# One block for load, norm, edge ranking and placement; norm scaling and early masks on ScalarE

### What is the reference?

```python
edge_index = jnp.stack([src, dst])          # 106250 edges, 6250 nodes
xn = _layernorm(x, axis=-1)                 # (x - m) / sqrt(v + 1e-05), x is 6250 x 256
x = x + _L0_gnn_ref(xn, edge_index, W1, b1, W2, b2, W3, b3, Wfc, bfc) \
      + _L0_mix_ref(xn[None], W_qkv, W_out, b_out)[0]
x = x + _L0_ffn_ref(_layernorm(x, axis=-1)[None], gamma, beta, Wr, br, W1, b1, W2, b2)[0]
# _gcn_conv: h = x @ W; msg = h[col] * dinv[row] * dinv[col]; out = segment_sum(msg, row) + b
```

### What was edited?

The three functions' parts for each engine are called from the one block of `place`; `load` and `rank_edges` no longer have blocks of their own. The order on each engine is as follows.

- VectorE: pads and edge keys, then the constants of the ranking (the four memsets that stood at the head of the second block, now ahead of the statistics, with the sum of two bias rows, which waits for all weights), then the row statistics, then the ranking. It no longer scales the rows; it makes `shift` = -mean * rstd.
- ScalarE: after the weight loads and the edge keys it makes the masks of six pairs (EARLY_PAIRS is 6, AHEAD is 3), then the square root, and then for each pair the scaling of the next pair's two tiles, the two `keep` copies of this pair, and the mask of the pair three ahead.
- GpSimd: its iota and presets follow its constants directly; the scatters start once the spots are known and the slots are cleared, ahead of the tables that VectorE makes after them.
- TensorE: a turn of tile t waits until t+1 tiles are scaled.

```diff
-            with dve.Fori(0, TILES // 7) as q:
-                for i in range(7):
-                    t = bass.ds(q * 7 + i, 1)
-                    dve.tensor_scalar(k.acc[:, t, 0:D], k.acc[:, t, 0:D], k.mean[:, t], k.rstd[:, t],
-                                      ALU.subtract, ALU.mult).then_inc(s_done, 1)
-            dve.wait_ge(s_done, TILES)
+        dve.scalar_tensor_tensor(out=k.shift, in0=k.mean[:, :], scalar=-1.0, in1=k.rstd[:, :], op0=ALU.mult, op1=ALU.mult
+                                 ).then_inc(s_var, 1)
...
+    loading, ranking = load(k, a), rank_edges(k)
     placing = Placing(k)
...
     with nc.Block() as block:
         @block.scalar
         def _(act):
+            loading.scalar(act)
+            ranking.scalar(act)
+            act.wait_ge(ranking.s_start, PAIRS)
+            act.wait_ge(ranking.s_empty, 16)
+            act.wait_ge(k.s_spotted, 4)
             act.activation(placing.numbers, k.iota[:, :], ACT.Copy).then_inc(placing.s_deg, 1)
...
         @block.tensor
         def _(pe):
+            ranking.tensor(pe)
+            pe.wait_ge(k.s_spotted, 1)
+            pe.wait_ge(k.context.s_negated, 2)
...
         @block.vector
         def _(dve):
+            loading.vector(dve)
+            ranking.constants(dve)
+            loading.statistics(dve)
+            ranking.vector(dve)
...
         @block.gpsimd
         def _(pool):
+            loading.gpsimd(pool)
+            ranking.gpsimd(pool)
+            pool.wait_ge(ranking.s_empty, 16)
+            pool.wait_ge(k.s_spotted, 1)
             placing.scatter(pool)
...
+    def constants(dve):
+
+        dve.memset(k.slot_dst[:, :].bitcast(F32), 0.0).then_inc(s_zero, 1)
+        dve.memset(zeros, 0.0).then_inc(s_link, 1)
+        dve.memset(zrow, 0.0).then_inc(s_link, 1)
+        dve.memset(packs, 0.0).then_inc(s_link, 1)
+        dve.wait_ge(k.s_w, k.weights)
+        dve.tensor_tensor(k.rb[:, :], k.rb[:, :], k.bfc[:, :], ALU.add).then_inc(s_link, 1)
+        n[0] = 4
...
         link(dve.scalar_tensor_tensor(out=high, in0=part, scalar=float(SLOTS), in1=chunk, op0=ALU.mult, op1=ALU.add))
         link(dve.tensor_copy(spot, high))
+        dve.sem_inc(k.s_spotted, 1)
...
-            act.wait_ge(context.s_preset, 6)
-            distance(0)
-            for q in range(PAIRS):
-                if q < PAIRS - 1:
-                    distance(q + 1)
-                find(q)
-                for t in range(2 * q, min(2 * q + 2, TILES)):
-                    context.keep(act, t)
-            context.negate(act)
+        def scale(t):
+            one = k.acc[:, t, 0:D]
+            act.activation(one, one, ACT.Identity, scale=k.rstd[:, t:t + 1], bias=k.shift[:, t:t + 1]).then_inc(k.s_normed, 1)
+        act.wait_ge(context.s_preset, 6)
+        act.wait_ge(k.s_const, 3)
+        act.wait_ge(k.s_key, 13)
+        distance(0)
+        for q in range(EARLY_PAIRS):
+            distance(q + 1)
+            find(q)
+        k.deviation(act)
+        act.wait_ge(k.s_var, 8)
+        for t in context.pair(0):
+            scale(t)
+        for q in range(PAIRS):
+            for t in context.pair(q + 1):
+                scale(t)
+            for t in context.pair(q):
+                context.keep(act, t)
+            if EARLY_PAIRS <= q + AHEAD < PAIRS:
+                if q + AHEAD < PAIRS - 1:
+                    distance(q + AHEAD + 1)
+                find(q + AHEAD)
+        context.negate(act)
...
+            for t in context.pair(q):
+                pe.wait_ge(k.s_normed, t + 1)
+                context.turn(pe, t)
```

More of the change, by code:

```diff
@@ L111, in allocate @@
     k.own = sb("own", [P, TILES])
+    k.shift = k.own[:, :]
     k.stats = sb("stats", [P, TILES, 6])
@@ new lines, in load, with sync @@
+    sem = k.sem
+    k.s_w, k.weights = sem("w_loaded"), 16 * 13
+    s_x, s_e, s_pad = sem("x_loaded"), sem("e_loaded"), sem("pad_zeroed")
+    s_key, s_stats, s_var, s_sqrt, k.s_normed = (sem(f"norm_{x}") for x in ("edge_keys", "stats", "var", "sqrt", "done"))
+    k.s_key, k.s_var = s_key, s_var
+    sm = k.small
+    def sync(sp):
+        for edge, name in ((k.edge[7], "src"), (k.edge[8], "dst")):
+            sp.dma_start(edge.bitcast(I32)[:, 0:FULL], a[name][0:EP * FULL].rearrange("(p c) -> p c", c=FULL)
+                         ).then_inc(s_e, 16)
+        sp.wait_ge(s_pad, 3)
+        for edge, name in ((k.edge[7], "src"), (k.edge[8], "dst")):
+            sp.dma_start(edge.bitcast(I32)[0:REST, FULL:FULL + 1], a[name][EP * FULL:EDGES].rearrange("(p c) -> p c", c=1)
+                         ).then_inc(s_e, 16)
+        for q in range(XPARTS):
+            at, end = x_part(q)
+            sp.dma_start(k.acc[:, at:end, 0:D], a["x"][at * P:end * P, :].rearrange("(t p) d -> p t d", p=P)
+                         ).then_inc(k.rows_moved[q], 16)
+        sp.dma_start(k.acc[0:LAST, TILES - 1, 0:D], a["x"][(TILES - 1) * P:NODES, :]).then_inc(s_x, 16)
+        sp.wait_ge(s_x, 16)
@@ new lines, in scalar, with get @@
+    def scalar(act):
+        def get(to, of):
+            act.dma_start(to, of).then_inc(k.s_w, 16)
+        get(k.Wqkv[:, :, :, :], a["L0_mix_W_qkv"].rearrange("(k p) (c n) -> p k c n", p=P, c=3))
+        get(k.Wout[:, :], a["L0_mix_W_out"])
+        rows = [(k.bias[0], "L0_gnn_b1"), (k.bias[1], "L0_gnn_b2"), (k.bias[2], "L0_gnn_b3"),
+                (k.rb, "L0_mix_b_out"), (k.bfc, "L0_gnn_bfc"), (k.br, "L0_ffn_br")]
+        for to, name in rows:
+            n = a[name].shape[0]
+            get(to[:, :], a[name].rearrange("(a n) -> a n", a=1).to_broadcast([P, n]))
+        get(k.Wr[:, :, :], a["L0_ffn_Wr"].rearrange("(k p) n -> p k n", p=P))
+        for to, name in ((k.gamma, "L0_ffn_gamma"), (k.beta, "L0_ffn_beta")):
+            for c in range(KD):
+                get(to[:, c:c + 1], a[name][c * P:(c + 1) * P].rearrange("(p n) -> p n", n=1))
+        assert k.weights == 16 * (7 + len(rows))
@@ new lines, in deviation, with gpsimd @@
+    def deviation(act):
+        act.wait_ge(s_var, 6)
+        act.activation(k.rstd[:, :], sm[:, 4, :], ACT.Sqrt, bias=k.eps[:, 0:1], scale=1.0 / D).then_inc(s_sqrt, 1)
+    k.deviation = deviation
+    def gpsimd(pool):
+        pool.memset(k.ident[:, :], 0.0).then_inc(k.s_const, 1)
+        pool.memset(k.lower[:, :], 1.0).then_inc(k.s_const, 1)
+        pool.memset(k.ones[:, :], 1.0)
+        pool.memset(k.eps[:, 0:1], EPS)
+        pool.memset(k.eps[:, 1:2], EPS * EPS)
+        for row in (k.iota16, k.iota):
+            pool.iota(row[:, :], pattern=[[1, row.shape[1]]], base=0, channel_multiplier=0,
+                      allow_small_or_imprecise_dtypes=True)
+        pool.wait_ge(k.s_const, 2)
+        pool.affine_select(out=k.ident[:, :], in_=k.ident[:, :], compare_op=ALU.not_equal, fill=1.0, base=0,
+                           pattern=[[-1, P]], channel_multiplier=1)
+        pool.affine_select(out=k.lower[:, :], in_=k.lower[:, :], compare_op=ALU.is_gt, fill=0.0, base=0,
+                           pattern=[[1, P]], channel_multiplier=-1).then_inc(k.s_const, 1)
@@ new lines, in vector, with link @@
+    def vector(dve):
+        dve.memset(k.acc[:, TILES - 1, 0:D], 0.0).then_inc(s_pad, 1)
+        dve.memset(k.edge[7].bitcast(I32)[:, FULL:EC], NO_TILE * P).then_inc(s_pad, 1)
+        dve.memset(k.edge[8].bitcast(I32)[:, FULL:EC], 0).then_inc(s_pad, 1)
+        hi, lo, key = k.edge[10], k.edge[11], k.slot_row[:, 0:EC]
+        equal, packed = k.edge[1], k.edge[6].bitcast(I32)
+        val = k.edge[2]
+        src, dst, tmp = (k.edge[i].bitcast(I32) for i in (7, 8, 9))
+        keyed = [0]
+        def link(ins):
+            keyed[0] += 1
+            ins.then_inc(s_key, 1)
+            dve.wait_ge(s_key, keyed[0])
+        dve.wait_ge(s_e, 64)
+        link(dve.tensor_scalar(tmp, src, SHIFT, None, ALU.logical_shift_right))
+        link(dve.tensor_copy(hi, tmp))
+        link(dve.tensor_tensor(equal, src, dst, ALU.is_equal))
+        link(dve.scalar_tensor_tensor(out=hi, in0=equal, scalar=float(LOOP), in1=hi, op0=ALU.mult, op1=ALU.add))
+        link(dve.tensor_scalar(tmp, tmp, 1, None, ALU.bitwise_and))
+        link(dve.tensor_copy(equal, tmp))
+        link(dve.scalar_tensor_tensor(out=key, in0=hi, scalar=2.0, in1=equal, op0=ALU.mult, op1=ALU.subtract))
+        link(dve.tensor_scalar(tmp, src, P - 1, None, ALU.bitwise_and))
+        link(dve.tensor_copy(lo, tmp))
+        link(dve.tensor_scalar(tmp, dst, 8, None, ALU.logical_shift_left))
+        link(dve.tensor_copy(val, tmp))
+        link(dve.scalar_tensor_tensor(out=val, in0=val, scalar=1.0, in1=lo, op0=ALU.add, op1=ALU.add))
+        link(dve.tensor_copy(packed, val))
@@ new lines, in statistics @@
+    def statistics(dve):
+        for t in range(TILES):
+            for q in range(XPARTS):
+                if t == x_part(q)[0]:
+                    dve.wait_ge(k.rows_moved[q], 16)
+            if t == TILES - 1:
+                dve.wait_ge(s_x, 16)
+            dve.bn_stats(k.stats[:, t, :], k.acc[:, t, 0:D]).then_inc(s_stats, 1)
```

(218 more changed lines are left out.)

290 lines of the change are left out of this document (2 added, 288 removed).

### Where does the old version spend its time?

How to read it: one execution, slowest core, us unless ns; L and a number is a source line. 1 busy time by engine, 2 the same in 40 slices (tenths; PEclk the granted TensorE clock), 3 DMA queues, 4 the chain that set the end, 5 groups by cost and what they waited for, 6 DMA issues and landing times. The chain is left out here.

```text
span 4500.2 us, 75353 instructions
## 1 busy us (share of the span) xinstructions
PE 3740.8 (83%) x12655; PEld 1899.3 (42%) x12656; DVE 2736.6 (61%) x5270; ACT 2117.0 (47%) x5763; POOL 3006.9 (67%) x3107
## 2 busy tenths in 40 slices
PE   3676998878778777799999999789999998679993
PEld 1354444444444444233333333233434444356662
DVE  8798888444444444466666666466666666554445
ACT  2266998444444444344444444345454544323221
POOL 1377776777777777577777777577777777444441
PEclk9788999799999999999999999999999999889997
DMA  2001001444444444577777777577777787611115
GB/s 83 0 2 58 0 1 33 122 132 128 131 130 130 132 127 131 167 219 220 221 221 218 221 218 222 172 217 222 221 220 221 221 257 220 192 57 61 60 58 191
DMA packets 274236, 658.90 MB, mean 146 GB/s; under 512 B 62155, under 2 KB 116362, under 8 KB 274156
## 3 DMA queue, kind: packets, MB, share of 16 engines
q0 software_dynamic: 191264, 556.55, 42.2%
q1 hardware_dynamic: 72096, 90.33, 5.9%
q10 hardware_dynamic: 10796, 11.14, 0.7%
HBM read 592.93 MB, written 65.78 MB: 146 GB/s over the span
## 5 line engine op out<-in xcount | busy, mean ns | idle before, releaser
L1339 POOL DMA_INDIRECT sb_work<-feats,sb_index x2424 | 2323.5, 959 | 811.5 <-issue 670.8
L1425 PE MATMUL bank<-sb_work 128*128 128x512 f32 (+1 forms) x4848 | 2089.4, 551 | 297.1 <-DMA sb_work<-feats,sb_index 250.7
L1364 DVE TENSOR_TENSOR sb_acc<-sb_acc,bank 128x512 f32 (+1 forms) x2424 | 1447.7, 597 | 1098.0 <-PE bank L1425 736.7
L1425 PEld LDWEIGHTS bank<-sb_work 128*128 128x128 f32 x4848 | 844.7, 195 | 1353.1 <-DVE sb_acc L1364 642.7
L1472 ACT ACTIVATE sb_work<-sb_iota,sb_slot_row 128x128 f32<-128x128 f32 x2424 | 769.9, 388 | 271.4 <-PE bank L1425 261.4
L1456 ACT ACTIVATE sb_index<-sb_slot_dst 128x8 int32 (+1 forms) x306 | 61.1, 202 | 1072.9 <-PE bank L1425 1062.9
L886 POOL DMA_INDIRECT slots<-sb_work x410 | 405.9, 990 | 130.0 <-issue 121.9
L1159 PE MATMUL bank<-sb_wts,sb_stage 128*128 128x512 f32 (+1 forms) x1176 | 451.2, 527 | 2.2 <-ACT sb_stage L1128 2.2
L1475 ACT ACTIVATE sb_work<-sb_work,sb_ones 128x512 f32<-128x512 f32 x606 | 437.3, 722 | 19.7
L855 PE MATMUL bank<-sb_work 128*128 128x440 f16 x1700 | 331.6, 351 | 25.5 <-DVE sb_work L822 13.1
L1159 PEld LDWEIGHTS bank<-sb_wts,sb_stage 128*128 128x128 f32 x1176 | 226.3, 193 | 203.1 <-issue 188.8
(11 more groups left out here) (294 smaller groups left out, 3024.5 us busy)
## 6 DMA issues: line engine op xcount, KB each, us to landing
sb_work<-feats,sb_index POOLq DMA_INDIRECT x2424, 3.6
feats<-sb_acc SPq DMA_DIRECT2D x98, 256.0 KB, 3.7
sb_work<-results SPq DMA_DIRECT2D x6, 1792.0 KB, 16.6
slots<-sb_work POOLq DMA_INDIRECT x410, 2.1
feats<-sb_acc SPq DMA_DIRECT2D x1, 6272.0 KB, 22.6
resid<-sb_mixing SPq DMA_DIRECT2D x49, 128.0 KB, 1.9
sb_stage<-resid SPq DMA_DIRECT2D x49, 128.0 KB, 3.5
y_rows<-sb_wts SPq DMA_DIRECT2D x49, 128.0 KB, 3.4
```

The lines of the kernel that those rows point to most:

```text
L1339: pool.indirect_dma_start(out=self.ring[:, s, 0:self.width], out_offset=None, in_=k.feats[self.layer][:, :], in_offset=bass.IndirectOffset ...
L1364: dve.tensor_tensor(k.acc[:, bass.ds(t, 1), 0:self.width], k.acc[:, bass.ds(t, 1), 0:self.width], k.bank[j % self.BANKS][:, 0:self.width]. ...
L1425: pe.matmul(k.bank[j % self.BANKS][:, 0:self.width], self.hot[:, j, :], self.ring[:, j, 0:self.width], start=True, stop=True).then_inc(sel ...
```

### What were the times without the change?

| what | us |
|---|---|
| median of three launches | 4506.63 (4504.83 to 4509.47) |
| the profiled launch | 4501.89 |
| span of its profile | 4500.2 |

### Did it help?

New time over old: 0.9914, so faster.

The changed kernel takes 4466.72 us (median of four launches, 4464.59 to 4468.22) against 4505.73 us in the same job: ratio 0.9914, 95% interval 0.9898 to 0.9929, so 39 us or 0.86% less. In a later job it took 4471.29 us against 4505.35 us: 0.9922, 0.9906 to 0.9939, 34 us less. The profiled launches differ by 4500.2 - 4466.5 = 33.7 us of span.

What follows compares the result with a forecast made beforehand. The prediction took VectorE to bound the kernel where the change acts; 19 us before the first prefix sum, 8 us of mask waits and 1 us of meeting sum to 28 us, giving 4479 us, between 4465 and 4495.

Steps and rivals of the forecast that it cites:

- 19 us until the first prefix sum: Between reciprocal of the deviation and first prefix sum, 20.9 us before: scaling leaves VectorE, memsets move; start about 19 us earlier.
- 8 us of waits inside the ranking: In the ranking, prefix sums waited 11.0 us for masks; with ScalarE three pairs ahead, 8 us was taken as gone.
- 1 us for the second meeting of the engines: Dropping the second meeting of all engines was to save about 1 us.
- VectorE bounds the part: In the ranking, VectorE's work sets the time; degrees, products and layers follow it, so a microsecond off is one off the end.
- about 1.5 us for the memsets moved ahead of the statistics: Memsets move to where VectorE waited some 1.9 us for rows, so about 1.5 us of them come back.
- The scaling costs ScalarE near 19 us: ScalarE, idle 55.6 us before its copies, gets 49 more scalings, near 19 us at 381 ns per copy.
- The way to slower: Scaling, turn and copy ring through ScalarE and TensorE delays masks: 55.6 - 28, a 28 us loss, 4534 us; chance of slower 0.04.
- The early scatters give nothing: Scatters before the tables gain nothing, as SyncE still waited 7.9 us for ScalarE's products after the last scatter.
- The meetings of the engines, 0.75 us and about 1 us: Before the ranking, the engines' meeting took 0.75 us of the old 20.9 us; dropping the second saves about 1 us.

### Why was the prediction right, and where its sum was short?

The forecast was 4479 us, between 4465 and 4495 us; the kernel took 4466.7 us, 1.7 us above the lower bound, and 4471.3 us in a second job. The forecast's sum of 28 us was 19 us until the first prefix sum, 8 us of waits inside the ranking and 1 us for the second meeting of the engines. The traces show 21.0 us and 14.5 us, 35.5 us in all, so the sum was 7.5 us short. The first median lies 12.3 us below the forecast and the second 7.7 us; what the sum doesn't explain of the first is no more than the two medians differ by (4.6 us) and some rounding.

**The cause.** The time fell because VectorE reaches the degree stage 35.5 us earlier, and everything behind it keeps its length, to within 1.3 us a stretch in the first trace and 3.2 us in the second. Two moves do nearly all of it: ScalarE makes the masks ahead of time, so that VectorE no longer waits for them (11.0 us before, none now), and ScalarE scales the rows in VectorE's place (15.9 us of VectorE's work). Undone one by one, by the start of the degree stage (us):

| masks made | rows scaled on VectorE | rows scaled on ScalarE |
|---|---|---|
| at the head of each step | 217.95 | 208.21 |
| six during the load, then three ahead | 199.29 | 185.01 |

The kernel before started it at 220.56 us. Each cell is one profiled launch; a second launch of the changed kernel started it at 186.81 us, so a difference of two cells is sure to some 2 us. The largest part is the lead of the masks: 18.7 us with the scaling on VectorE, 23.2 us with it on ScalarE. The scaling's move brings 14.3 us with the lead, and 9.7 us without it. Putting all in one block, with the moved memsets and early scatters, brings 2.6 us by itself. The chain 2.6 + 18.7 + 14.3 gives the 35.6 us by construction; the order of the steps decides how it is shared out. Of the 21.0 us before the first prefix sum, 3.7 come with the one block, 1.6 with the early masks and 15.75 with the scaling's move. The ranking itself grew by 1.1 us with the one block, shrank by 17.1 us with the early masks and grew by 1.5 us with the scaling's move (the two small ones are within the 2 us by which launches differ). The medians follow: 4505.4 us before, 4500.7 with one block alone, 4484.8 with the masks ahead as well, 4466.7 and 4471.3 us with all.

**VectorE bounds the part, and a microsecond off it is one off the end: right.** The degree stage came 35.5 us earlier, the first gather 34.5 us, the end of the profiled launch 33.7 us. The medians differ by 39 and by 34 us in two jobs; the changed kernel's own two medians lie 4.6 us apart, so the 39 us need no cause beyond the 35.5.

**The first prefix sum about 19 us earlier: right, 21.0 us.** The forecast let the scaling and the meeting go from VectorE and charged about 1.5 us for the memsets moved ahead of the statistics. The statistics ended 1.1 us later, but ScalarE had loaded the table of the square root 5 us ahead, and VectorE's wait for it fell from 1.8 to 0.4 us. The forecast did not see that a mask made early also brings the load forward.

**8 us of waits gone inside the ranking, and 1 us of the second meeting: too small, 14.5 us.** This is the mis-sized term. The forecast counted only the waits for masks, but VectorE also waited for TensorE there. Of the 11.0 us for which the prefix sums waited on masks, all went, not three quarters; and waits that the forecast left standing went with them: those for the slot totals from TensorE fell from 4.7 to 2.0 us, that for the last starts, 1.3 us, vanished. With masks made at the head of each step, and the rest as changed, the totals' wait was 4.3 us again; but the unedited kernel showed 4.2 us too in its second launch, so that part varies by 2 us from launch to launch and can't be credited to the lead alone.

**The scaling costs ScalarE near 19 us: wrong, 26.6 us.** The forecast took the 381 ns of a copy out of PSUM for it; a scaling took 595 ns (49 of them make 29.2 us, but neighbours overlap, and ScalarE was busy with them for 26.6 us). ScalarE had 55.6 us of idle time before its copies and absorbed it (29.4 us are left), so the miss cost little: the ranking is 146.6 us with the scaling on ScalarE and 145.1 us without. The Trainium skill ("ScalarE: Activation LUTs", section "What ACT_TABLE_LOAD costs") says that an activation with immediate scale and bias takes 186 ns + 0.833 ns per element of a row, and each per-partition operand some 93 ns more. By that, an estimate for 256 elements with a per-row scale and shift is 186 + 213 + 186 = 585 ns, and this trace agrees with its 595 ns.

**The way to slower, all of ScalarE's idle time landing on the masks, 4534 us: it didn't come, and not only because of the lead.** The forecast feared that scalings, turns and copies would hold up the masks. A part of this is real: with the masks made at the head of each step, VectorE waited 18.0 us for them when ScalarE scaled the rows and 12.6 us when VectorE did. But 18.0 us is far from the 55.6 us of idle time that the forecast let land on the masks, and even then the kernel took 4493.1 us, 12.8 us less than the kernel before. With the lead, VectorE waited for no mask.

**The early scatters give nothing: right.** With the scatters held back until the tables are made, the last of them came 9.8 us later and the wait for ScalarE's products behind them shrank from 20.6 to 9.2 us; the first gather came no later. That kernel's median, 4473.0 us, is within 2 us of the unedited kernel's second median, 4471.3 us, but 6 us above its first, 4466.7 us. In the trace the excess lies behind the first gather, in the three layers, where it isn't explained; so "nothing" is shown up to the first gather, and to some 5 us for the whole kernel.

**The meetings of the engines, 0.75 us and about 1 us: read rightly, but not their consequence.** The old kernel's VectorE was idle 0.75 us at the first and 0.8 us behind the second. With a meeting put back between statistics and ranking, the degree stage came 12.7 us later, and the kernel took 4480.8 us. Of this, 5.85 us stand before the first prefix sum: some 0.3 us for the meeting itself, 1.3 us for the table load, which stands behind the variance again, 1.3 us for GpSimd's presets, which had to wait for the meeting too, and 2.9 us for the first mask and its two distances. The other 6.9 us are waits for TensorE, as scalings and turns now queue behind six masks.

### What carries over to other kernels?

A meeting of all engines can look cheap in the timeline (0.75 and 0.8 us of VectorE's idle time here); ask instead which engine could work ahead if it weren't there, and whose waits that would take away. Count the lead as what it removes on the bounding engine over all later steps (here all 11 us of its waits for masks, and more once the helper had extra work), and put work onto a helper engine only together with a lead, since the move alone brought 9.7 of its 14.3 us. Price an operation by a row of the same operand kinds, not only of the same shape.

### What did the runs show of the hardware that was not expected?

- ScalarE took 595 ns for a 128 x 256 float32 scaling with a scale and a shift per row, but 376 ns for a copy of the same shape out of PSUM; VectorE had done the same scaling in 404 ns with two operands per row. No run separates what the two operands per row cost ScalarE from what the place of the input does.
- ScalarE's table load (1.28 us) stood behind the wait for the variance when the square root was ScalarE's first operation, and ahead of it when other activations came first in the same block.
- The three layers, by unchanged instructions, took 3139.1 to 3147.1 us in eight profiled launches, which limits what a median can say of a difference of 5 us; positions at the start of the trace resolve some 2 us.
